# A two-layer graph network on one core: node parts of 128 instead of 256, read one and a half groups behind

**Profile.** The page is one execution under the profiler, slowest core; times in us unless marked ns, Lnnn a source line. Parts: engine busy times, 40 slices in busy tenths (PEclk is TensorE's granted clock), DMA queues, the critical chain, the costliest instruction groups (busy, mean ns, idle before and its releaser), DMA issues.

```text
span 3168.0 us, 39394 instructions
## 1 busy us (share of the span) xinstructions
PE 2250.3 (71%) x13108; PEld 2155.2 (68%) x13108; DVE 1557.1 (49%) x4523; ACT 314.9 (10%) x619; POOL 2382.0 (75%) x2519
## 2 busy tenths in 40 slices
PE   2679888888888888888888888865554555555455
PEld 1578787887887788888878888864444444445454
DVE  6464333334333433433343333336677777777345
ACT  2111111101111111111111111100000000000011
POOL 7777777777777777777777777777777777777775
PEclk8887777767767777767777777755566555565566
DMA  4954444444444444444444444332222222222333
GB/s 115 312 149 122 123 125 122 115 120 122 123 122 122 123 120 119 122 122 122 123 121 122 118 122 120 112 92 53 63 63 68 67 64 63 73 71 73 88 83 80
DMA packets 257287, 345.12 MB, mean 109 GB/s; under 512 B 46928, under 2 KB 189877, under 8 KB 257078
## 3 DMA queue, kind: packets, MB, share of 16 engines
q0 software_dynamic: 104240, 262.83, 30.2%
q1 hardware_dynamic: 127398, 66.86, 7.2%
q10 hardware_dynamic: 25440, 12.85, 1.4%
HBM read 310.81 MB, written 44.38 MB: 112 GB/s over the span
## 4 chain that ended last, share of the span: by engine, by line
POOL 73%; issue 24%; PE 1%; DMA 1%; DVE 0%; ACT 0%; DVEq 0%; POOLq 0%; SPq 0%; ACTq 0%
POOL rows L1656 43%; POOL rows L1683 25%; POOL rows L1652 3%; POOL rows L568 1%; POOL rows L1667 0%; PE zps L2263 0%; PE tps L2303 0%; DMA rows<-x_x_rows,src_t 0%; DMA x_x_rows<-xout 0%; DMA rows<-x_rows,picked_mem 0%; PE yps L2275 0%; ACT xout L1706 0%; DVE stats L1782 0%; DVE xout L1776 0%; DVE acc L1914 0%
## 5 line engine op out<-in xcount | busy, mean ns | idle before, releaser
L1656 POOL DMA_INDIRECT rows<-x_x_rows,src_t x1501 | 1423.7, 949 | 457.2 <-issue 455.1
L2263 PE MATMUL zps<-acc,rows 128*128 128x168 f32 x3322 | 749.8, 384 | 284.3 <-DMA rows<-x_x_rows,src_t 279.1
L2263 PEld LDWEIGHTS zps<-acc,rows 128*128 128x128 f32 x3322 | 642.5, 243 | 306.7 <-DMA rows<-x_x_rows,src_t 198.6
L1683 POOL DMA_INDIRECT rows<-x_rows,picked_mem x686 | 649.1, 946 | 209.1 <-issue 209.1
L2388 PE MATMUL zps<-acc,rows 128*128 128x128 f32 x1372 | 320.6, 408 | 400.7 <-DMA rows<-x_rows,picked_mem 390.9
L1914 DVE TENSOR_TENSOR acc<-acc,tps 128x21 f32 x831 | 147.0, 177 | 921.2 <-PE tps L2303 800.0
L2388 PEld LDWEIGHTS zps<-acc,rows 128*128 128x128 f32 x1372 | 277.0, 300 | 435.7 <-DMA rows<-x_rows,picked_mem 268.0
L2303 PE MATMUL tps<-acc,picked_mem 128*128 128x168 f32 (+2 forms) x2288 | 489.0, 389 | 31.3 <-ACT acc L1732 20.5
L2275 PEld LDWEIGHTS yps<-oh,rows 128*128 128x128 f32 x3002 | 501.6, 246 | 0.0
L2303 PEld LDWEIGHTS tps<-acc,picked_mem 128*128 128x128 f32 x2288 | 455.6, 273 | 43.1 <-ACT acc L1732 24.1
L2275 PE MATMUL yps<-oh,rows 128*128 128x21 f32 x3002 | 472.3, 298 | 0.0
(11 more groups left out here) (296 smaller groups left out, 1491.5 us busy)
## 6 DMA issues: line engine op xcount, KB each, us to landing
rows<-x_x_rows,src_t POOLq DMA_INDIRECT x1501, 2.8
erep<-in_edge_type_dram SPq DMA_DIRECT2D x207, 64.0 KB
x_x_rows<-zrow ACTq DMA_DIRECT2D x20, 576.0 KB, 3.7
x_x_rows<-in_x_dram SPq DMA_DIRECT2D x20, 576.0 KB
rows<-x_rows,picked_mem POOLq DMA_INDIRECT x686, 2.5
x_rows<-xout SPq DMA_DIRECT2D x49, 128.0 KB
xin<-in_x_dram SPq DMA_DIRECT2D x48, 128.0 KB
out_dram<-xout SPq DMA_DIRECT2D x24, 256.0 KB, 2.5
```

Source lines behind the costliest of these rows:

```text
L1656: gather = pool.indirect_dma_start(out=wide_rows[:, g % WIDE_SLOTS, c, :], out_offset=None, in_=table, in_offset=bass.IndirectOffsetOnAxis ...
L1683: pool.indirect_dma_start(out=rows[:, j % SLOTS, c, :], out_offset=None, in_=x1_rows[0:n_nodes, :], in_offset=bass.IndirectOffsetOnAxis(ap ...
L2263: last = nc.tensor.matmul(zwins[g % 2][:, c // HALF, c % HALF // 2], slot_rows(g, c), a[:, g % 4, c], start=(c % 2 == 0), stop=(c % 2 == 1 ...
```

**Starting point.**

- median of 3 runs: 3172.16 us (3169.48 to 3172.83)
- profiled execution: 3169.36 us, span 3168.0 us
- busy, share of the span: GpSimd 75%, TensorE matmul 71%, weight load 68%, VectorE 49%, ScalarE 10%
- granted TensorE clock, mean: 0.683
- store of a part beside x (L1543), from issue to landing: 1.8 / 2.1 / 2.7 us (least, median, most)
- chain that ended last: GpSimd 73%, issue 24%, all else under 2%

**Reference program.**

```python
# x (12500,128) f32; src, dst, edge types (212500,), sorted by dst
def layer0(x):
    W = jnp.einsum('rb,bio->rio', w_comp, weight)          # 16 relations, 8 bases
    h = jnp.einsum('ni,rio->rno', x, W)
    return segment_sum(h[etypes, src], dst) + h_bias
def layer1(x):
    agg = segment_sum(x[src], dst) / maximum(deg, 1)[:, None]
    return x @ W_self + b_self + agg @ W_neigh
x = layernorm(x + layer0(x))      # x1
x = layernorm(x + layer1(x))
```

**Patch.** A part is one tile of 128 nodes instead of two, so there are 97 parts instead of 49. A part is read 3 half groups after its completion instead of 4. The turn of a part is issued after the first two chunks of the next group's first half instead of after all four. VectorE normalises the part with one tensor_scalar (subtract mean, multiply by the reciprocal) in place of ScalarE's activation with a scale and a shift. The runs that are projected together now follow the smaller parts: one or two groups, and the last group of each part by itself. ScalarE's clearing of an older part moves ahead of the root.

```diff
@@ -37,15 +37,15 @@
 TPH = 4
 QUAD = TPH * P
 SHIFT = 3 * QUAD
-TPP = 2
+TPP = 1
 PART = TPP * P
 PLAIN = 20
-READABLE = 4
-FIRST_PARTS = 3
+READABLE = 3
+FIRST_PARTS = 4
 SETTLING = 8
 RUN = 5
 HELD = 2
-FRONT = 44
+FRONT = 88
 THIN = 11
 DRIFT = 100
 SWAY = 36
@@ -87,7 +87,7 @@
     assert nodes_p >= n_nodes + SPAN and rest_nodes > 0 and tiles_p == TPH * bodies
     last_quad = n_nodes // QUAD
     last_tiles = ntiles - last_quad * TPH
-    last_part = n_nodes // PART
+    last_part = (full_ntiles - 1) // TPP
     last_part_tiles = ntiles - last_part * TPP
     per_group = CPG * P // PART
     HALF = UNROLL // 2
@@ -101,7 +101,10 @@
         return groups if k == last_quad else (17 * (k + 1) + 3) // 2
 
     def done_at(k):
-        return groups if k == last_part else (17 * (k + 1) + 2 * per_group - 1) // per_group
+        if k == last_part:
+            return groups
+        in_order = (17 * (k + 1) + 2 * per_group - 1) // per_group
+        return max(in_order, 6 if k == 0 else 9 + k)
 
     def readable(h):
         return per_group * (max(h - READABLE, 2) // 2 - 1)
@@ -1266,7 +1269,7 @@
             for k in range(all_parts):
                 g0, g1 = done_at(k - 1) if k else 0, done_at(k)
                 middle = [2] if k == 0 else [last_group] if k == last_part else \
-                    sorted({g0 + 2, g1 - 1}) if k >= 2 else []
+                    [g1 - 1] if g1 - g0 > 1 and k >= 2 else []
                 bounds = [g0] + middle + [g1]
                 runs += [(r0, r1, k, r0 == g0) for r0, r1 in zip(bounds[:-1], bounds[1:])]
             run_of = {g: r for r, (r0, r1, k, first) in enumerate(runs) for g in range(r0, r1)}
@@ -1277,7 +1280,7 @@
             cleared_at = {done_at(k) + 2: k for k in range(all_parts)}
             assert len(out_at) == all_parts and done_at(last_part - 1) + 1 == last_group - 1
             loops_at = {(2, 3, 4, 8)[k]: k for k in range(len(quads))}
-            assert runs[0][1] == 2 and done_at(0) == 6 and done_at(1) == 10
+            assert runs[0][1] == 2 and done_at(0) == 6 and done_at(1) == 10 and len(out_at) == all_parts
 
 
             ybanks = [t[:, :, :].rearrange("p t e -> p (t e)") for t in tps]
@@ -1711,21 +1714,23 @@
 
                         n0 = k * PART
                         act.wait_ge(n1.product, k + 1)
-                        nc.scalar.copy(mem[:, SHIFT + n0:SHIFT + n0 + PART],
-                                       zero[:, 0:1].to_broadcast([P, PART])).then_inc(n1.zeroed, 1)
+                        width = part_tiles(k) * P
+                        nc.scalar.copy(mem[:, SHIFT + n0:SHIFT + n0 + width],
+                                       zero[:, 0:1].to_broadcast([P, width])).then_inc(n1.zeroed, 1)
                         if k == last_part:
                             act.wait_ge(last_degrees, 16)
                         else:
                             act.wait_ge(stored1[k % 2], stores(k))
-                        nc.scalar.copy(mem[:, 2 * SHIFT + n0:2 * SHIFT + n0 + PART],
-                                       bias_col[:, 0:1].to_broadcast([P, PART])).then_inc(n1.zeroed, 1)
+                        nc.scalar.copy(mem[:, 2 * SHIFT + n0:2 * SHIFT + n0 + width],
+                                       bias_col[:, 0:1].to_broadcast([P, width])).then_inc(n1.zeroed, 1)
 
                     for g in range(groups + 8):
                         if g * table_step < full_rows:
                             lay_zeros(g * table_step, min((g + 1) * table_step, full_rows))
+                        if g in cleared_at:
+                            clear_part(cleared_at[g])
                         if g in out_at:
                             roots_of(n1, out_at[g])
-                            normalise_quad(n1, out_at[g])
                         if g < groups:
                             act.wait_ge(w1.z_done, g + 1)
                             after(act, w1.y_done, run_of[g])
@@ -1735,8 +1740,6 @@
                             q, m = quads[loops_at[g]]
                             act.wait_ge(s_loops, loops_at[g] + 1)
                             nc.scalar.copy(loops_b[:, q * P:(q + m) * P], tps[1][:, 0:m, :]).then_inc(s_loopc, 1)
-                        if g in cleared_at:
-                            clear_part(cleared_at[g])
 
                     def keep_x1t(k):
                         m = tiles_of(k)
@@ -1796,6 +1799,16 @@
                         nc.vector.scalar_tensor_tensor(out=shift[:, 0:m], in0=mv[:, 0:m, 0], scalar=-1.0, in1=rstd[:, 0:m],
                                                        op0=ALU.mult, op1=ALU.mult).then_inc(n.factors, 1)
 
+                    def normalise_part(k):
+                        dve.wait_ge(n1.std, k + 1)
+                        m = part_tiles(k)
+                        nc.vector.reciprocal(rstd[:, 0:m], std[:, 0:m]).then_inc(n1.rstd, 1)
+                        dve.wait_ge(n1.rstd, k + 1)
+                        for j in range(m):
+                            normed = x_out_of(n1, k)[:, j, :]
+                            last = nc.vector.tensor_scalar(normed, normed, mv[:, j, 0:1], rstd[:, j:j + 1], ALU.subtract, ALU.mult)
+                        last.then_inc(n1.norm, 1)
+
                     def part_done(k):
                         if k >= 2:
                             dve.wait_ge(stored1[k % 2], stores(k - 2))
@@ -1804,7 +1817,7 @@
                         add_windows(n1, k, tps[1])
                         after(dve, n1.zeroed, 2 * (k - 1))
                         quad_stats(n1, k)
-                        quad_factors(n1, k)
+                        normalise_part(k)
 
                     def quad_out(k):
 
@@ -1954,6 +1967,7 @@
                     relations_onehot(0)
                     scale(0)
                     scale(1)
+                    nc.vector.memset(xin[:, last_part % 2, TPP:last_part_tiles], 0.0)
                     nc.vector.memset(mem[:, nodes_p:nodes_p + 2 * SHIFT], 0.0).then_inc(marked, 1)
                     dve.wait_ge(marked, 1)
                     for g in range(groups + 6):
@@ -2262,6 +2276,8 @@
                         for c in half_of(g, h):
                             last = nc.tensor.matmul(zwins[g % 2][:, c // HALF, c % HALF // 2], slot_rows(g, c), a[:, g % 4, c],
                                                     start=(c % 2 == 0), stop=(c % 2 == 1 or c == real_chunks(g) - 1))
+                            if c == 1 and g in out_at:
+                                turn_part(out_at[g])
                         if h:
                             last.then_inc(w1.z_done, 1)
 
@@ -2311,10 +2327,8 @@
                         if coefficients_due and g not in out_at:
                             scale_by_relation(g // HALF + 1)
                         sum_half(g, 0)
-                        if g in out_at:
-                            turn_part(out_at[g])
-                            if coefficients_due:
-                                scale_by_relation(g // HALF + 1)
+                        if g in out_at and coefficients_due:
+                            scale_by_relation(g // HALF + 1)
                         early_half(g, 0)
                         sum_half(g, 1)
                         early_half(g, 1)
```

**Effect.** The kernel now needs 2.3% more time.

The changed kernel takes 3244.04 us (median of 9 runs, 3224.59 to 3266.99); the kernel before takes 3171.51 us over 10 runs beside it. The ratio is 1.0231, with a 95% interval of 1.0205 to 1.0257: 72.5 us slower. The profiled execution of the changed kernel took 3232.25 us, at a mean granted clock of 0.670 (before: 0.683); it is 12 us faster than the median, so the profile shows a little less than the whole loss. One of the four executions of the kernel with the lightest projection, further down, took 6374.75 us; its ratio leaves that one out, and without it its median is 3218.48 us in place of 3219.35.

What follows compares the result with a forecast made beforehand. The prediction took GpSimd's gathers to bound the kernel. It summed 3172 - 11 (gathers) + 23 (waits) + 10 (projections) to some 3190 us, and took 3184 us, range 3158 to 3225.

Steps and rivals of the forecast that it cites:

- GpSimd sets the pace, 1.25 us a gather: Both sweeps: an indirect gather ends every 1.25 us on GpSimd, which waits for almost nothing else.
- Nine gathers saved, 11 us: Late gathers: x1 becomes readable 1.5 groups earlier, so late columns fall from 686 to 677, saving 11 us.
- The shortened chain, 2.3 us: Turn, add, stats, normalisation and store of a part: the change shortens this chain by about 2.3 us.
- 0.5 for one tile: Chain of a part: one tile instead of two in turn, add, stats and store saves 0.5 us.
- 1.1 for the normalisation: Chain of a part: VectorE's normalisation replaces two ScalarE activations of 0.88 us, a hand-over and the shift, saving 1.1 us.
- the 0.7 us for the earlier turn: Chain of a part: issuing the turn two chunks earlier saves 0.7 us.
- Waits of 23 us, 0.27 us per part: GpSimd's reads of x1: some 8 of 21 stores land late, 0.27 us per part on average, 23 us over some 85 parts.
- 21 boundaries of the kernel before: Where parts would be read: store issue lies from 3.8 us ahead of the new read point to 1.4 us behind.
- 2.1 us to land: Store of a part of x1: it takes about 2.1 us from issue to land.
- Another 10 us for the added projections: TensorE: four runs in 4.25 groups instead of three make it lag more, adding perhaps 10 us.
- since a wait of GpSimd also lets TensorE catch up: Reason given for taking 3184 us rather than the summed some 3190 us.

**Why the prediction was wrong.**

The prediction was 3184 us, 12 us slower, with a range up to 3225; measured were 3244 us and 72.5 us slower. The direction was right, and so was the mechanism in the main, waits of GpSimd for stores that land late. The size was off by a factor of six, because these waits were put at 23 us and came to 63.

**The main cause** is that GpSimd, whose stream of gathers sets the end, has to wait for parts of x1 that have not landed: the change moves the read of each part 5 us earlier in GpSimd's order, doubles the number of parts, and adds projection runs that make TensorE's lateness vary more. Between two profiles the idle time before the first sweep's gathers rose by 72.3 us: 62.8 us in 36 waits for stores, of up to 7.2 us, and 9.6 us in one wait for a slot, a buffer of rows that TensorE frees, near the start of the double rows. With the read alone put back to four half groups the changed kernel took 3186.04 us instead of 3244.04. With parts of 256 and their projection runs put back instead it took 3188.59 us. Neither half makes the loss: 15 and 17 us apart, 72.5 together.

**GpSimd sets the pace, 1.25 us a gather: right.** The span changed by the change in its gathers and waits (+61 of +62.5 us).

**Nine gathers saved, 11 us: right.** 686 became 677, and 11.3 us came off.

**The shortened chain, 2.3 us: partly right.** From the turn to the store's issue it went from 3.76 to 2.53 us on average, 1.2 us less, where 1.6 was forecast (0.5 for one tile, 1.1 for the normalisation). Of the 0.7 us for the earlier turn nothing is left. TensorE now stands still for VectorE's last additions in the middle of the half: from 400 to 1900 us it waited 20.5 us in 43 turns, against 3.3 us in 4. Set against the gather at which the changed kernel reads a part, the store was issued 1.26 us ahead on average in the kernel before (38 parts, from 300 us on), and 2.35 us ahead in the changed kernel with the read put back (77 parts), where waits hardly disturb the order. That is 1.1 us earlier, and not 2.3.

**Waits of 23 us, 0.27 us per part: this step failed.** It took 21 boundaries of the kernel before and moved them all forward by one amount, as if the backlog would keep its spread. It did not. The standard deviation of that same distance, from the store's issue to the gather, is 1.28 us in the kernel before, 2.24 us in the kernel before with nothing but a fourth projection run per part added (38 parts each), and 2.08 us with parts of 128 and the read put back (77 parts): the added projections widen it, while the mean stays (1.27 us ahead with the fourth run). A wait comes only from the late tail. From a store's issue to the gather that waited for it the changed kernel took 1.8 us at least and 2.2 us in the median. With 1.8 us the 77 distances leave 26 parts late by 0.57 us per part over all, twice the forecast, and with 2.2 us 34 parts by 0.73. The profile of the changed kernel shows 36 waits and 0.71 (62.8 us beyond the issue time, 88 parts).

How much of it is the spread can be estimated from the same distances. Those of the kernel before, moved forward by the 1.1 us that came, leave 0.27 us per part with 1.8 us and 0.45 with 2.2, so the wider spread adds some 0.3 us per part, or 26 us over 88 parts. That 0.27 is also the forecast's own figure is luck. Its 21 distances were read too late (at the latest 1.4 us behind the gather, where the trace has 0.6), and its chain was shortened by too much. Read rightly, moved by the forecast's 2.3 us and with its 2.1 us to land, only two of 38 parts would have been late, by 0.02 us per part.

**Another 10 us for the added projections: a fair size for them alone.** Adding a fourth projection run per part of 256 to the kernel before cost 15.6 us, and in the changed kernel the one wait for a slot took 9.6 us. But the term was added to the waits as a separate one, while the runs also widen the spread, which at the short deadline falls on twice as many stores. What the forecast took off again "since a wait of GpSimd also lets TensorE catch up" is not seen: the distances of the kernel that hardly waits foretell 0.57 to 0.73 us per part, and with the waits it was 0.71. (The forecast's sum, 3172 - 11 + 23 + 10, comes to 3194 and not to 3190, so it took off 10 us and not 6.)

**TensorE's work is not a dial that can be turned alone.** With seven of eight basis products left out of one run in every second part, the changed kernel took 3245.31 us, and with them left out in every part from the third on 3219.35 us: the granted clock over the span went from 0.670 to 0.649 and 0.638. So lighter work was paid back by slower work. At this light work, and a clock of 0.64 in the middle of the sweep either way, putting the read back took the kernel from 3219.35 to 3175.39 us. So the short deadline costs some 44 us even at this light work, with the same work and nearly the same clock on both sides. The Trainium skill, "TensorE: Matmul & The Clock Gate", section "Part 1: The HAM clock gate (the “warmup” mystery)", says that the throttled clock is the default and that activity releases it; by this rule less work means a lower clock, and the traces agree, 0.638 for the lightest work at the short deadline. But it does not order all runs: the kernel before, with 13108 recorded matmuls, had 0.683, the changed one with 13826 had 0.670, and the kernel before with the fourth projection run had 0.687 with 13844. So something beside the amount of work counts, and no run here shows what.

**What stays open:** how the 62 us that the earlier read adds to parts of 128 (58 measured and some 4 for the gathers) split between the number of deadlines and the wider spread at an equal clock; the 26 us above are an estimate. No run held the clock while it took work away. Nor was the turn's new place or VectorE's normalisation ever put back by itself.

**What to carry to other kernels.**

When a consumer's deadline is moved closer, measure by how much the data now comes ahead of it at every boundary, and look at the tail and not at the mean; then ask what else in the change widens that spread, since a shorter margin, more deadlines and a busier producer can cost far more together than each alone: here 72.5 us against 15 and 17. With parts of 128, 5 us of margin bought three gathers, 3.8 us, and cost 62. And a lightened TensorE is no clean experiment unless the granted clock is compared in both runs.

**What the hardware showed that was not expected.**

Less TensorE work lowered its granted clock. With the read put back and hardly a wait, leaving out 94 x 7 products took it from 0.674 to 0.635 over the span. At the short deadline, with the same products left out, TensorE was still busy for 1301 of 1500 us in the middle of the sweep (0.64), against 1338 us (0.70) with all of them, and the mean of the first sweep's basis sums rose from 402 to 429 ns for the same 3322 products:

```profile
L2277 PE MATMUL zps<-acc,rows 128*128 128x168 f32 x3322 | 814.6, 402 | 181.2 <-DMA rows<-x_x_rows,src_t 177.4
```

```profile
L2277 PE MATMUL zps<-acc,rows 128*128 128x168 f32 x3322 | 887.6, 429 | 252.1 <-DMA rows<-x_x_rows,src_t 248.3
```

The first is the changed kernel's row, the second that with the lightest projection at the short deadline. The spread of the times grew as well: the changed kernel's nine runs lie within 42 us, the ten of the kernel before within 6; no run shows why.
